# Projecting q and k transposed, passing them through memory in bf16 pieces, and re-dealing the attention into 10 packs

**Profiler page.** One profiled execution on the slowest core, in us unless ns is written; L12 is line 12 of the kernel. 1 busy time (PEld: TensorE's weight loads), 2 busy tenths in 40 slices (PEclk: granted clock), 3 DMA queues, 4 the chain that ended last, 5 costly groups with the idle time before them and its releaser, 6 DMA issues. The chain is left out here.

```text
span 1423.9 us, 23822 instructions
## 1 busy us (share of the span) xinstructions
PE 1120.6 (79%) x7206; PEld 696.1 (49%) x7206; DVE 848.4 (60%) x1768; ACT 686.5 (48%) x1070; POOL 356.2 (25%) x542
## 2 busy tenths in 40 slices
PE   3887999999973789879999999635629999899940
PEld 2666333333321457653333333224529888888830
DVE  2454977777702577878777776035733656565636
ACT  3454065566561346642655655513314666566611
POOL 1020021111110343201111112114631344354423
PEclk9877599999996888876999999856759999999975
DMA  3000000000004200000000000033123677677644
GB/s 107 1 1 0 2 9 10 9 9 9 13 9 126 64 25 1 1 1 1 10 11 10 9 9 10 11 105 79 34 82 134 218 245 231 221 237 235 209 152 158
DMA packets 60180, 99.95 MB, mean 70 GB/s; under 512 B 18572, under 2 KB 36364, under 8 KB 56662
## 3 DMA queue, kind: packets, MB, share of 16 engines
q1 hardware_dynamic: 50774, 77.10, 17.5%
q0 software_dynamic: 9344, 22.07, 4.7%
HBM read 81.26 MB, written 22.71 MB: 73 GB/s over the span
## 5 line engine op out<-in xcount | busy, mean ns | idle before, releaser
L1001 DVE TENSOR_REDUCE b_mraw<-b_psU 128x1 f32<-128x512 f32 (+3 forms) x768 | 384.1, 551 | 115.3 <-PE b_psU L1027 69.2
L982 ACT ACTIVATE b_pt<-b_psE 128x1024 f32<-128x1024 f32 (+1 forms) x384 | 295.8, 813 | 211.8 <-PE b_psE L1044 210.3
L1024 PE MATMUL b_psU<-k,q 96*128 (+4 forms) x768 | 249.1, 361 | 14.5 <-PEq L56 3.6
L1044 PE MATMUL b_psE<-q,k 99*128 (+4 forms) x768 | 189.8, 334 | 23.0 <-ACT b_pt L982 17.5
L1064 PE MATMUL b_psO<-b_pt,b_vg 128*32 128x512 f32 (+3 forms) x1536 | 164.2, 515 | 15.0 <-ACT b_ob L972 11.0
L1024 PEld LDWEIGHTS b_psU<-k,q 96*128 (+1 forms) x768 | 76.7, 100 | 196.3 <-DVE b_mraw L1001 83.7
L1498 PE MATMUL m_psG<-m_x_hi,m_gu_hi 128*128 128x256 f32 x416 | 121.0, 291 | 0.0
L926 POOL TENSOR_SCALAR_AFFINE_SELECT b_pt<-b_pt 128x512 f32<-128x512 f32 (+1 forms) x96 | 74.4, 792 | 180.3 <-ACT b_pt L982 180.2
L1044 PEld LDWEIGHTS b_psE<-q,k 99*128 (+1 forms) x768 | 66.0, 99 | 108.3 <-ACT b_pt L982 43.1
L1498 PE MATMUL m_psG<-m_x_lo,m_gu_hi 128*128 128x256 f32 x416 | 118.9, 286 | 0.0
L1498 PE MATMUL m_psG<-m_x_hi,m_gu_lo 128*128 128x256 f32 x416 | 118.9, 286 | 0.0
(11 more groups left out here) (268 smaller groups left out, 2002.0 us busy)
## 6 DMA issues: line engine op xcount, KB each, us to landing
m_raw_gu<-in_gu SPq DMA_DIRECT2D x27, 1024.0 KB, 4.9
m_raw_dn<-in_dn SPq DMA_DIRECT2D x27, 512.0 KB, 4.2
ctx_scratch<-b_ob SPq DMA_DIRECT2D x128, 32.0 KB
c_inv<-rden_scratch SPq DMA_DIRECT2D x64, 64.0 KB
c_ctx_raw<-ctx_scratch SPq DMA_DIRECT2D x16, 256.0 KB, 3.8
x<-in_x SPq DMA_DIRECT2D x8, 256.0 KB, 4.6
den_scratch<-b_ob SPq DMA_DIRECT2D x128, 2.0 KB
c_w_raw<-in_wd SPq DMA_DIRECT2D x8, 256.0 KB, 3.3
```

Source lines behind the costliest of these rows:

```text
L982: nc.scalar.activation(pt[n % P_BUFS][:, j, 0:width], psE[u % 2][:, 0:width], ACT.Exp, scale=scale).then_inc(s_p, 1)
L1001: nc.vector.tensor_reduce(mraw[:, (u // len(UNITS)) * NB + qb, slot:slot + 1], psU[u % U_BUFS][:, 0:nk], AX.X, ALU.max).then_inc(s_max, 1)
L1024: last = nc.tensor.matmul(out[:, 0:nk], head(gm, j, qb * P, P), keys(gm, k0, nk), start=True, stop=not diagonal)
L1044: last = nc.tensor.matmul(psE[u % 2][:, col:col + w], keys(g, kb * P, P, STACK + MROWS), head(g, j, q0, w, STACK + MROWS), start=True, sto ...
```

**Starting point.**

| | before |
|---|---|
| time, median of 3 runs | 1425.49 us (1420.55 to 1428.0) |
| span of the profiled execution | 1423.9 us |
| TensorE matmul busy | 1120.6 us (79%), 7206 instructions |
| VectorE busy | 848.4 us (60%) |
| ScalarE busy | 686.5 us (48%) |
| units, TensorE | 249.1 us, x768 |
| scores, TensorE | 189.8 us, x768 |
| values, TensorE | 164.2 us, x1536 |
| maxima, VectorE | 384.1 us, x768 |
| exponentials, ScalarE | 295.8 us, x384 |

**Reference program.**

```python
qkv = layernorm(x) @ w_qkv.T + b_qkv              # 32 query heads, 8 key/value heads, 16 wide
q, k = rope(q, cos, sin), rope(k, cos, sin)
k, v = repeat(k, 4), repeat(v, 4)                 # 4 query heads share one key head: a group
scores = where(causal_mask, einsum('bqhd,bkhd->bhqk', q, k) * scale, min)
ctx = einsum('bhqk,bkhd->bqhd', softmax(scores), v)
x = x + layernorm(ctx @ w_dense.T + b_dense)
```

**Modification.** Both parts go together.

*Projection.* The weights become the stationary operand and 256 tokens stream: q and k come out transposed, a feature on each partition, in six chunks of 128 features (q in four, k in two, the second with its halves swapped); v keeps its layout. A bias is added by VectorE together with the RoPE multiplication instead of by a product with a row of ones. RoPE's sums move to GpSimd. The three bf16 pieces are stored to memory, and no stack is transposed. The attention loads each group's 96 rows from there, the first four groups at its start.

*Attention.* Scores and exponentials go in packs of at most 512 columns, ten for a group, with three score banks and four unit banks. Units of a group are sorted by width and dealt one wide, one narrow, at fixed places between the scores; values of a pack follow at fixed places about two packs later. The loop over groups is written out, so that every address is a constant.

```diff
-SLOTS = 6
-STACK = SLOTS * HD
+PARTS = 3
+STACK = 6 * HD
+QUART = 2 * P
+CHUNKS = 7
+WCOLS = CHUNKS * P
...
-A_HOPS = ["a_rstd", "a_apply", "a_turn", "a_high", "a_low", "a_project", "a_project2", "a_rope", "s_high", "s_rest", "s_middle",
-          "s_rest2", "s_low", "s_turn01", "s_take01", "s_turn23", "s_take23", "s_take_k"]
+A_HOPS = ["a_rstd", "a_apply", "a_turn", "a_high", "a_low", "p_q0a", "p_q0b", "p_q1a", "p_q1b", "p_ka", "p_kb", "p_va",
+          "p_vb", "r_hi", "r_lo", "r_mid", "r_end"]
...
+            def keep(m):
+
+                quarter, u = m // 3, m % 3
+                at = slice(quarter * QUART, (quarter + 1) * QUART)
+                sp.wait_ge(s_low, m + 1)
+                for part, piece in enumerate(pieces[m % 3]):
+                    if u < 2:
+                        sp.dma_start(io["q_parts"][part, u, :, :, at].rearrange("f p t -> p f t"), piece[:]
+                                     ).then_inc(s_keep[m % 3], 16)
+                    else:
+                        sp.dma_start(io["k_parts"][part, :, at], piece[:, 0, :]).then_inc(s_keep[m % 3], 16)
...
+            def rope_high(i, u):
+                if i % 2 == 0:
+                    return
+                m = 3 * (i // 2) + u
+                width = 2 if u < 2 else 1
+                act.wait_ge(s_turned, adds(m + 1))
+                if m >= 3:
+                    act.wait_ge(s_keep[m % 3], 16 * PARTS * (m // 3))
+                nc.scalar.copy(pieces[m % 3][0][:, 0:width, :], turned[m % 3][:, 0:width, :]).then_inc(s_high, 1)
...
+            def rope_add(i, u):
+                if i % 2 == 0:
+                    return
+                m = 3 * (i // 2) + u
+                pool.wait_ge(s_rope, ropes(m + 1))
+                if m >= 3:
+                    pool.wait_ge(s_low, m - 2)
+                c, s_, out = t_cos[m % 2], t_sin[m % 2], turned[m % 3]
+                if u < 2:
+                    nc.gpsimd.tensor_tensor(out[:, 0, :], c[:, 0, :], s_[:, 1, :], ALU.subtract).then_inc(s_turned, 1)
+                    nc.gpsimd.tensor_tensor(out[:, 1, :], c[:, 1, :], s_[:, 0, :], ALU.add).then_inc(s_turned, 1)
+                else:
+                    nc.gpsimd.tensor_tensor(out[:, 0, :], c[:, 0, :], s_[:, 0, :], ALU.add).then_inc(s_turned, 1)
...
+            def rope(i, u):
+                if i % 2 == 0:
+                    return
+                quarter = i // 2
+                m = 3 * quarter + u
+                at = slice(quarter * QUART, (quarter + 1) * QUART)
+                dve.wait_ge(s_qk, m + 1)
+                if m >= 2:
+                    dve.wait_ge(s_turned, adds(m - 1))
+                out, c, s_ = psQ[m % 2], t_cos[m % 2], t_sin[m % 2]
+                if u == 2:
...
+                            nc.vector.tensor_tensor(dst[:, 0, :], out[:, half, :], table[:, at], ALU.mult).then_inc(s_rope, 1)
+                    return
...
+            def rope_rest(i, u):
+                if i % 2 == 0:
+                    return
+                m = 3 * (i // 2) + u
+                width = 2 if u < 2 else 1
+                dve.wait_ge(s_high, m + 1)
+                nc.vector.tensor_tensor(turned[m % 3][:, 0:width, :], turned[m % 3][:, 0:width, :],
+                                        pieces[m % 3][0][:, 0:width, :], ALU.subtract).then_inc(s_rest, 1)
...
-            def turn_stack(i, u, out):
-                for j in range(8):
-                    last = nc.tensor.transpose(out[0:STACK, j, :],
-                                               stack[i % 2][:, 8 * u + j, :, :].rearrange("p s d -> p (s d)"),
-                                               identb[:])
-                last.then_inc(s_stp, 1)
-
-            def s_turn01(i):
-                pe.wait_ge(s_low, 2 * i + 2)
-                if i >= 1:
-                    pe.wait_ge(s_ste_dve, 3 * i - 1)
...
+            def parts_of(i, u, half):
+                if i % 2 == 0:
+                    return
+                quarter = i // 2
+                m = 3 * quarter + u
+                if half == 0:
+                    if m == 0:
+                        pe.wait_ge(s_w_lo, len(splits))
+                    if u == 0:
+                        pe.wait_ge(s_n_lo, i + 1)
+                    if m >= 2:
+                        pe.wait_ge(s_rope, ropes(m - 1))
+                at = slice((2 * u + half) * P, (2 * u + half + 1) * P)
+                hi, lo = n_hi[quarter % 2], n_lo[quarter % 2]
+                for k in range(KC):
+                    for j, (wt, a) in enumerate(((wq_hi, hi), (wq_hi, lo), (wq_lo, hi))):
+                        last = nc.tensor.matmul(psQ[m % 2][:, half, :], wt[:, k, at], a[:, k, :],
...
+                for k in range(KC):
+                    for j, (a, wt) in enumerate(((hi, wq_hi), (hi, wq_lo), (lo, wq_hi))):
+                        last = nc.tensor.matmul(psV[:, half, :], a[:, k, at], wt[:, k, cols],
+                                                start=(k == 0 and j == 0), stop=(k == KC - 1 and j == 2))
+                last.then_inc(s_vp, 1)
 
...
-STEPS = []
-for _c in range(S // 512):
-    _q0 = 512 * _c
-    for _kb in range(0, 4 * _c, 2):
-        STEPS.append((_c, [(_kb, _q0, 512, 0), (_kb + 1, _q0, 512, 512)]))
-    _d = 4 * _c
-    STEPS.append((_c, [(_d, _q0, 512, 0), (_d + 1, _q0 + 128, 384, 512), (_d + 3, _q0 + 384, 128, 896)]))
-    STEPS.append((_c, [(_d + 2, _q0 + 256, 256, 0)]))
-N_STEPS = len(STEPS)
-FIRST_HALF = 2
-
-UNITS = [(qb, k0, min(512, (qb + 1) * P - k0), k0 // 512) for qb in range(NB) for k0 in range(0, (qb + 1) * P, 512)]
-N_UNITS = REP * len(UNITS)
-
-
-UNITS_WITH_STEP = [11, 7, 8, 9, 9, 4]
-TURN = 4
-AHEAD = sum(UNITS_WITH_STEP[TURN:])
-assert sum(UNITS_WITH_STEP) == N_UNITS and len(UNITS_WITH_STEP) == N_STEPS
-P_BUFS = 3
-assert N_STEPS % P_BUFS == 0
...
+PACKS = [(0, [(0, 0, 512, 0)]), (0, [(3, 384, 128, 0), (1, 128, 384, 128)]), (0, [(2, 256, 256, 0)])]
+PACKS += [(1, [(kb, 512, 512, 0)]) for kb in range(5)]
+PACKS += [(1, [(7, 896, 128, 0), (5, 640, 384, 128)]), (1, [(6, 768, 256, 0)])]
+N_PACKS = len(PACKS)
+FIRST_HALF = 3
+DIAGONAL = [n for n, (c, tiles) in enumerate(PACKS) if tiles[0][0] >= 4 * c]
+
+MAXIMA = REP * NB
+UNITS = [(j, qb, k0, min(512, (qb + 1) * P - k0)) for j in range(REP) for qb in range(NB)
+         for k0 in range(0, (qb + 1) * P, 512)]
+UNITS.sort(key=lambda unit: -unit[3])
+N_UNITS = len(UNITS)
+UNITS = [UNITS[u // 2 if u % 2 == 0 else N_UNITS - 1 - u // 2] for u in range(N_UNITS)]
+
+
+UNITS_AFTER = [(1, 1, 1, 1), (2, 1, 1, 1), (1, 2, 1, 1), (1, 0, 1, 3), (0, 1, 2, 2), (1, 1, 1, 1), (2, 1, 1, 1),
+               (1, 1, 2, 0), (2, 1, 2, 1), (1, 1, 1, 2)]
+VALUES_AT = {(1, 0, 0): 2, (2, 0, 1): 1, (4, 2, 1): 2, (5, 2, 1): 2, (8, 0, 1): 2, (9, 1, 1): 1}
+LAG = 2
+TURN_AT = (8, 2, 0)
+AHEAD = 13
+BEFORE_TURN = AHEAD + sum(sum(row) for row in UNITS_AFTER[:TURN_AT[0]]) + sum(UNITS_AFTER[TURN_AT[0]][:TURN_AT[1]]) - N_UNITS
+assert sum(sum(row) for row in UNITS_AFTER) == N_UNITS and sum(VALUES_AT.values()) == N_PACKS and BEFORE_TURN >= 0
+P_BUFS = 6
+U_BUFS = 4
 assert N_UNITS % U_BUFS == 0
+E_BUFS = 3
 
...
+        q = b.sb("q", [STACK + MROWS, NH, S], BF16)
+        k = b.sb("k", [STACK + MROWS, NKV, S], BF16)
+        pt = [b.sb(f"pt{n}", [P, REP, 512]) for n in range(P_BUFS)]
...
         psU = [b.ps(f"psU{n}", [P, 512]) for n in range(U_BUFS)]
-        psE = [b.ps(f"psE{n}", [P, 1024]) for n in range(2)]
+        psE = [b.ps(f"psE{n}", [P, 512]) for n in range(E_BUFS)]
         psO = b.ps("psO", [P, 512])
 
-        psX = psE[0][0:MROWS * REP * NB, 0:P // 2].bitcast(BF16)
-        (s_ones, s_pre, s_vg, s_unit, s_max, s_nm, s_m, s_m3, s_mTp, s_mT, s_mrow, s_sc, s_p, s_causal, s_pv, s_ob) = map(
-            sem, ("s_ones", "s_pre", "s_vg", "s_unit", "s_max", "s_nm", "s_m", "s_m3", "s_mTp", "s_mT", "s_mrow", "s_sc",
...
-        def over_groups(eng, prologue, body):
-
-            prologue()
-            body(0)
-            with eng.Fori(1, NKV - 2) as g:
-                body(g)
-            body(NKV - 2)
-            body(NKV - 1)
...
+            def load(g):
+
+                c, h0 = g // 4, 4 * (g % 4)
+                row = 0
+                for part in range(PARTS):
+                    copies = PARTS - part
+                    q_rows = io["q_parts"][part, c].rearrange("f (d h) t -> (f d) h t", h=2 * NKV)[:, h0:h0 + REP, :]
+                    k_rows = io["k_parts"][0:copies].rearrange("a (r g) t -> r a g t", g=NKV)[:, :, g, :]
+                    into = slice(row, row + copies * HD)
+                    sp.dma_start(q[into, g * REP:(g + 1) * REP, :].rearrange("p h t -> p (h t)"),
+                                 q_rows.rearrange("r h t -> r (h t)").unsqueeze(1).to_broadcast([HD, copies, REP * S])
+                                 ).then_inc(s_stack[g], 16)
+                    sp.dma_start(k[into, g, :], k_rows).then_inc(s_stack[g], 16)
+                    row += copies * HD
...
+            for g in range(4):
+                load(g)
```

(129 more changed lines are left out.)

476 lines of the change are left out of this document (201 added, 275 removed).

**Estimate beforehand.** The prediction took TensorE to bound both changed stages. It summed 46 us from the attentions plus 30 from the projections minus 18 for the detours, 58 off 1425, so 1367 us, range 1310 to 1418.

**After the run.** The edit saved 8.4% of the run time.

The changed kernel took 1304.22 us (median of 4 runs, 1302.62 to 1306.77) against 1424.97 us (1420.55 to 1428.0): a ratio of 0.9163, 95% interval 0.914 to 0.9186. The prediction said 1367 us, 1310 to 1418; faster was right, and the gain is twice the one forecast.

A forecast was written before the change was run, and what follows sets the result against it.

The forecast's parts named there:

- Attention: In the steady part of both attentions: less waiting of TensorE, 2 x 23 = 46 us less.
- a0: In the first projection stage: transposes and bias products go, new products cost some 85 us; 15 us less counted.
- constant addresses: In the attention: constant addresses take away most of the 18.7 us that TensorE's unit loads wait for issue.
- a third of 27.1 us of waits in 100: In the attention: of at most 27.1 us of waits in 100, a third counted as gain, 9 in 100.
- VectorE leaves room, but not much: In the attention: VectorE, busy 74%, has room for the 46 us gain but not for much more.
- Dealing wide and narrow: In the attention: a fourth bank with widths dealt wide, narrow takes away most of the 8.4 us of bank waits.
- the price of a product: In the first projection stage: 288 products for q and k at about 0.28 to 0.31 us, some 85 us.
- The transposes of a0: In the first projection stage: stack transposes, 21.6 us busy with 16.8 idle before, go.
- c0 and the detour: Second layer's projection: 15 us less; at each attention start a store and load through memory adds 9 us, twice, 18.
- The other side: TensorE full in the first attention, few us gained; wide exponentials and memory detours cost 15 us a layer: 1440 us; slower 0.09.

**Why the prediction had the right sign and half the size.**

**The main cause.** The gain of 120 us (1425 to 1304 us) has two sources: 74.4 us in the two attentions and 40.2 us in the first projection stage, a0. In the attention the cause is more PSUM banks: two double banks for scores became three single ones, and the one saved became a fourth bank for units, so that TensorE can run further ahead before it must wait for ScalarE or VectorE to empty one. The period of a group fell from 33.04 to 28.27 us. With one unit bank taken away again the period was 30.05 us, with one score bank taken away 32.06, with both 32.45, about what the old kernel takes with its loop over groups written out (32.16). The waits follow: over four groups TensorE's weight loads wait 35.2 us for unit and score banks in the old kernel with its loop written out, 21.1 in the changed one, and 47.3 when both banks are taken away. Step by step, of the 4.77 us: loop written out 0.88; half-width packs and fixed places, with three unit banks and two score banks, -0.29; third score bank 2.40; fourth unit bank 1.78. In the time of both attentions the two banks make 67.1 of the 74.4 us. The split between the two depends on the order: with the unit bank put back first, it is worth 0.39 us a group and the score bank 3.79. How much of this belongs to the banks and how much to places that were laid out for them is not separated.

In a0 the cause is that TensorE's products of one block waited for the preparation of that block, with the stack transposes between, and ran at a mean clock of 0.80. In the changed kernel they follow each other at a clock of 1.00, and no transposes are left: the stretch of products fell from 103 to 54 us. The old projection, with its blocks prepared ahead and without transposes, came to a stretch of 64.6 us and had the first unit of attention at 100.4 us, against 141.6 before and 101.4 in the changed kernel. That the same two things make the gain in the changed kernel is inferred from this; no run has the new projection with either taken back.

**Attention: right place, wrong cause, a size too small.** The prediction put 46 us on the two attentions, mostly because constant addresses would take away time that TensorE loses to issue, and counted a third of 27.1 us of waits in 100. Constant addresses alone, with the loop of the old kernel written out, gave 9 us (1421.09 to 1412.05): 16.4 us of issue went in four groups, and 16.4 us more were spent waiting for VectorE to empty a unit bank. The first step that failed is the reading of issue as a cost of its own. It was the first of two waits in a row, and the trace before could have told: its last period, in which TensorE's code is outside the loop already (361.10 to 393.61 us), is 32.5 us. The second is that the third score bank has no term in the sum. Only 2.3 us in 100 were spent waiting for a score bank before, but with half-width packs on two banks this wait became 36.6 us in four groups, and the third bank was worth 2.40 to 3.79 us of every group, the larger part of the gain. The Trainium skill, page "Perfetto Trace Analysis", section "Matmul Optimizations", advises to use all 8 PSUM banks. With two of them unused the new attention took 32.45 us a group, which agrees. But both kernels do use all 8 (3 + 2 x 2 + 1 and 4 + 3 + 1), and with all addresses constant they still take 32.16 and 28.27 us, so here the split among the users counts too.

**VectorE leaves room, but not much: too strict.** VectorE is busy 82% of a steady stretch now, 74% before, and TensorE issues 7.83 products a microsecond in place of 6.82. Room was there.

**Dealing wide and narrow: no part in it.** The prediction gave it a share of the bank waits. With the old order of units and four banks the period is 28.22 us against 28.27, and the time 1296.6 us.

**a0: the largest single error.** The prediction counted 15 us of gain, 9 of which the detour through memory would take back; the stage gave 40.2 net. The step that failed is the price of a product. It set 288 products of 256 columns at their duration of 0.28 to 0.31 us, some 85 us, against about 84 us for all products before, summed up from durations too, so that the new products seemed to eat up most of what the transposes free. But products overlap: at full clock those of 256 columns begin 0.117 us apart, so the 288 need about 34 us, and the 96 of v, 0.11 us apart, 11 more. A duration in a row is how long one product is in flight, not what it costs. The old products would need about 33 us by the same measure (96 of 512 columns at 0.23 us and 96 of 256), so cheaper products are not the gain either. What the sum had no term for is the rest of the old stretch of 103 us: the half clock, the waits and the order. The 15 us is not worked out from the prediction's own terms. The Trainium skill says the same of durations, page "TensorE: Matmul & The Clock Gate", section "Back-to-back issue gap": the spacing "is what matters for sustained throughput", N / 2.4 + 2.5 ns, which makes 109 ns for 256 columns (an estimate by that page, for the isolated gap); the trace agrees to within a tenth, with 117. For a stream of weight loads and products, which this is, the same section gives less at 512 columns, 131 ns; here it was 0.23 us, and the measurement decides.

**The transposes of a0: right to name them, wrong in how they pay.** Left out alone, they bring the first unit from 141.6 to 130.1 us and shorten the stretch of products by only 4.6 us: they had filled a gap, which then stands open for 3.54 us in a block while TensorE waits for the low part of that block. Another order of the products alone brings 19.4 us of that stretch, both together 38.2, and the first unit then comes at 100.4 us, the changed kernel's at 101.4. The changed kernel does both: it has no transposes, and it projects one stretch of tokens while the next is prepared.

**c0 and the detour: nearly right net, not for the reason given.** Forecast 15 off and 9 back, measured 7.1 off net. The prediction saw the detour as an addition. But from the end of the last product to the first unit of b1 it is 16.1 us before and after: the pieces, the store and the load take as long as the pieces and the transposes of the last block did, though TensorE is idle for all 16.1 us of it now and only for part before. In a0 this distance is 16.6 us before and 15.5 after. So at neither place did the detour take anything back against what it replaced, and the 7.1 us of c0 went ahead of its last product. What they consist of is not shown by any run.

**The other side.** The strongest way to the other side, "TensorE in b0 is truly full", did not hold: busy 94% of the time, it issued 13% fewer products than it could at the same clock.

**What to carry to other kernels.**

Price a pipelined engine by the distance between the starts of its instructions, and judge its headroom by instructions per microsecond at a known clock, not by its busy share. When one wait of an engine is removed, look at what the next instruction waits for: the gain is only the part that the second wait doesn't take back, and a trace in which the first wait is already missing somewhere answers that for nothing. Where two consumers share PSUM, try halving the wider tile: with three unit banks on either side, three single score banks took 30.05 us a group here, where two double ones took 32.16 in the old kernel with its loop written out, and that freed a bank for the other consumer. Two single ones were not enough (32.45 us). Before adding a detour to a sum, look at what it replaces in the same place.

**What was not expected of the hardware.**

With the transposes left out, after an idle gap of 3.54 us in a0, TensorE's products of 512 columns began 0.43 us apart (the lower level, 1.2 GHz) and later in the same block 0.23 us apart (2.4 GHz). With the order changed, where the gap was 1.48 us and transposes followed it, they were 0.23 us apart from the second on:

```profile
64.78 1.06 PE L761 MATMUL a_psS<-identb,a_stack 128*96 128x128 bf16 x16 [1.48 <-DVE q L605]
...
66.83 0.50 PE L684 MATMUL a_psQ<-a_wq_hi,a_n_hi 128*128 128x512 f32 x1
67.17 0.39 PE L684 MATMUL a_psQ<-a_wq_lo,a_n_hi 128*128 128x512 f32 x1
67.40 0.40 PE L684 MATMUL a_psQ<-a_wq_hi,a_n_lo 128*128 128x512 f32 x1
```

So the gap of 3.54 us cost more than its own length, by 0.2 us for each product that began at the lower level. The clock from 40 to 100 us was 0.78 without transposes, 0.82 before, and 0.93 with another order of the same work. Taking work off TensorE thus lowered its clock here, and gave back part of what it saved.
